# Moving two transposes from the matrix engine to DMA in a quantized adaptive-FFN kernel

### What does this kernel compute?

```python
# x: (16, 512, 512) fp32; w: (16, 8); W_base: (512, 512); As: (8, 16, 512); Bs: (8, 512, 16); rhs: (512, 512)
out = jnp.einsum('btc,oc->bto', x, W_base) + b_base
h = jnp.einsum('btc,erc->bter', x, As)
lora = jnp.einsum('bter,eor,be->bto', h, Bs, w)
lhs = out + lora * 2.0

lhs_scale = max(absmax over the last axis, 1e-12) / 127      # per token
rhs_scale = max(absmax over axis 0, 1e-12) / 127             # per output column
q_lhs = clip(round(lhs / lhs_scale), -127, 127).astype(int8)
q_rhs = clip(round(rhs / rhs_scale), -127, 127).astype(int8)
acc = dot_general(q_lhs, q_rhs, int32)
result = x + acc.astype(float32) * lhs_scale * rhs_scale
```

### What does the change do?

The four TensorE transposes per tile and the copy of their result by ScalarE are gone. ScalarE rounds into `q_mag`, a second ScalarE instruction subtracts the constant and writes bf16 integers `q`, and a DMA transpose issued from the sync engine writes them to `q_t`. The FFN weights' integers are transposed in the same way. The integer product of a tile comes four tiles after its first product instead of two. The four PSUM banks this needs for `y_ps` come from `t_ps`. All repeated loads are issued from ScalarE's queue, with the residual in halves; stores and transposes are issued from the sync engine's. In the beginning the first effective weight stays in PSUM, the first tile's product is made of three fp32r matmuls per chunk like the others instead of one in fp32, and the warm-up is six matmuls instead of eight. The order of work on VectorE, ScalarE and GpSimd is new, and the casts of batch 1's tokens that VectorE did are ScalarE's.

```diff
...
         y_inv = sb("y_inv", [P, NT])
-        q = sb("q", [P, 2, O])
-        q_t = sb("q_t", [P, 2, KO, P], bf16)
+        q_mag = sb("q_mag", [P, 2, O])
+        q = sb("q", [P, NT, O], bf16)
+        q_t = sb("q_t", [P, NT, KO, P], bf16)
         z = sb("z", [P, 2, N])
         w_ps = [pb(f"w_ps{i}", [P, O]) for i in range(2)]
-        y_ps = [pb(f"y_ps{i}", [P, O]) for i in range(2)]
-        t_ps = [pb(f"t_ps{i}", [P, O]) for i in range(2)]
+        y_ps = [pb(f"y_ps{i}", [P, O]) for i in range(NT)]
         z_ps = [pb(f"z_ps{i}", [P, N]) for i in range(2)]
+        first_ps = [y_ps[2], y_ps[3], z_ps[0], z_ps[1]]
...
+            def turn(j):
+                t = j % NT
+                sp.wait_ge(q_set, j + 1)
+                wait(sp, z_mm, j - NT + 1)
+                sp.dma_start_transpose(q_t[:, t], q[:, t]).then_inc(q_t_in[t], 16)
...
+            for j in range(TILES):
+                turn(j)
+                if j == 0:
+                    for n in range(NB):
+                        sp.wait_ge(f_int_set, n + 1)
+                        sp.dma_start_transpose(f_q[:, :, n * P:(n + 1) * P], f_int[:, n]).then_inc(f_q_in, 16)
+                if j >= 5 and j % 2 == 1:
+                    store_two(j - 4)
...
             def first_fold(k):
-                wait(pe, w_eff_set, k - 1)
-                nc.tensor.matmul(w_ps[k % 2][:], a_chunk(a_gated, 0, k), b_raw[:],
+                nc.tensor.matmul(first_ps[k][:], a_chunk(a_gated, 0, k), b_raw[:],
                                  start=True, stop=True).then_inc(folded, 1)
...
-            def first_product_chunk(k):
-                pe.wait_ge(w_eff_set, k + 1)
-                mm = nc.tensor.matmul(y_ps[0][:], xt[:, 0, k, 0:P], w_first[:, k],
-                                      start=(k == 0), stop=(k == KC - 1))
...
-            def transposes(j, t):
-                wait(pe, q_set, j + 1)
-                wait(pe, q_t_set, j - 1)
-                to = t_ps[t % 2][:].bitcast(bf16)
-                for k in range(KO):
-                    tr = nc.tensor.transpose(to[:, k * P:(k + 1) * P], halves(q[:, t % 2])[:, k * P:(k + 1) * P],
-                                             ident_bf[:])
-                tr.then_inc(q_transposed, 1)
...
-                wait(pe, q_t_set, j + 1)
+            def int8_product(j, b, t):
+                wait(pe, q_t_in[t], 16 * b + 16)
                 wait(pe, z_set, j - 1)
                 for k in range(KO):
-                    mm = nc.tensor.matmul(z_ps[t % 2][:], q_t[:, t % 2, k], f_q[:, k],
+                    mm = nc.tensor.matmul(z_ps[t % 2][:], q_t[:, t, k], f_q[:, k],
                                           start=(k == 0), stop=(k == KO - 1))
                 mm.then_inc(z_mm, 1)
...
+                nc.tensor.matmul(y_ps[0][:], warm[:, 0:P], warm[:], start=True, stop=True)
             pe.wait_ge(a_gated_set, 1)
             pe.wait_ge(b_in, 16)
-            for k in range(3):
+            for k in range(KC):
                 first_fold(k)
-            pe.wait_ge(xt_first_in[0], 16)
-            first_product_chunk(0)
-            first_fold(3)
-            for k in range(1, KC):
-                first_product_chunk(k)
...
-                            if first and n == 3:
+                            if t == 0:
+                                wait(pe, a_hi_set, b + 1)
+                                wait(pe, a_lo_set, b + 1)
+                            if first and n == 0:
+                                pe.wait_ge(b_lo_set, 1)
+                            fold(NT * b + NT + t, 1 - s, t, not (first and n < 2))
+                        if first and n == 3:
+                            spread_ffn_scale()
+                        if not (first and s == 0):
+                            if first and n == 4:
+                                pe.wait_ge(f_q_in, 16 * NB)
                                 pe.wait_ge(f_scale_set, 1)
-                            transposes(j - 1, (t - 1) % NT)
-                        if first and n == 3:
-                            pe.wait_ge(f_q_set, 2)
-                            int8_product(0, 0)
-                        if not (first and n < 3 or last and n == PT - 2):
-                            int8_product(j - 2, (t - 2) % NT)
+                            int8_product(j - NT, b - 1, t)
+                        product(j, b, s, t, first and s == 0)
             pairs(pe, pair)
-            int8_product(TILES - 2, NT - 2)
-            transposes(TILES - 1, NT - 1)
-            pe.wait_ge(q_t_set, TILES)
+            for t in range(NT - 1):
+                int8_product(TILES - NT + t, B - 1, t)
+            pe.wait_ge(q_t_in[NT - 1], 16 * B)
             for h in range(2):
                 for k in range(KO):
...
-                nc.scalar.activation(q[:, t % 2], y_ps[t % 2][:], ACT.Copy, bias=MAGIC + Q_OFF,
-                                     scale=y_inv[:, t:t + 1]).then_inc(q_set, 1)
-            def take_transposed(j, t):
-                wait(act, q_transposed, j + 1)
-                wait(act, z_mm, j - 1)
-                nc.scalar.activation(q_t[:, t % 2].rearrange("p k c -> p (k c)"),
-                                     t_ps[t % 2][:].bitcast(i16)[:, 0:O], ACT.Copy,
-                                     bias=-Q_OFF).then_inc(q_t_set, 1)
...
+            def integers(j, b, t):
+                wait(act, q_mag_set, j + 1)
+                wait(act, q_t_in[t], 16 * b)
+                nc.scalar.activation(q[:, t], q_mag[:, t % 2], ACT.Copy, bias=-MAGIC).then_inc(q_set, 1)
...
+            def load_xt(b, s):
+                wait(act, xt_hi_set, NT * b - NT)
+                wait(act, xt_lo_set, NT * b - NT)
+                act.dma_start(xt[:, s], x_t[bass.ds(b, 1)].rearrange("b (p k) t -> (b p) k t", k=KC)
+                              ).then_inc(xt_in[s], 16)
+            def load_x(b, s, h):
+                wait(act, out_set, NT * b - 2 * NT + H * (h + 1))
+                act.dma_start(x_res[:, s, h * H:(h + 1) * H], x_half(b, h)).then_inc(x_in[2 * s + h], 16)
+            act.dma_start(b_raw[:], lora_b).then_inc(b_in, 16)
+            for t in range(2):
+                act.dma_start(xt[:, 0, :, t * P:(t + 1) * P], first_tile(t)).then_inc(xt_first_in[t], 16)
...
                         if first and n == 0:
-                            quantize(0, 0)
-                        if not (first and n <= 1):
-                            quantize(j - 1, (t - 1) % NT)
+                            first_tokens_hi(2)
+                            first_tokens_hi(3)
                         if not (last and s == 1):
+                            tokens_hi(i + s, j + NT, 1 - s, t)
                             weights_hi(j + NT, 1 - s, t)
-                        if not (last and s == 1 or first and s == 0):
-                            tokens_hi(i + s, 1 - s, t)
-                        if not (first and n == 0):
-                            take_transposed(j - 1, (t - 1) % NT)
-                        if first and n == 1:
-                            quantize_ffn_weights()
                         if t == 1 and not last:
                             gated_a_hi(b + 2, s)
-                        if first and n == 2:
-                            take_ffn_weights()
+                        if first and n == 1:
+                            round_ffn_weights()
+                        if first and n == 3:
+                            take_ffn_scale()
+                        if t == (2 if first and s == 0 else 0) and not last:
+                            load_xt(b + 2, s)
+                        if t == 0 and not (first and s == 0):
+                            load_x(b, s, 1)
+                        if t == 2 and not (last and s == 1):
+                            load_x(b + 1, 1 - s, 0)
...
             def first_weights_lo(k):
                 dve.wait_ge(w_hi_set, k + 1)
-                nc.vector.tensor_tensor(w_lo[:, 0, k], w_first[:, k], w_hi[:, 0, k].bitcast(fp32),
+                nc.vector.tensor_tensor(w_lo[:, 0, k], first_ps[k][:], w_hi[:, 0, k].bitcast(fp32),
...
             def pair(i, first, last):
                 for s in range(2):
                     b = 2 * i + s
+                    folds = not (last and s == 1)
                     for t in range(NT):
                         j = NT * b + t
                         n = NT * s + t
+                        p = (t - 1) % NT
                         if first and n == 0:
+                            weights(NT, 0)
                             ffn_max(0)
-                            rows(0, 0)
-                            weights(NT, 0)
-                            ffn_max(1)
                             weights_lo(NT, 1, 0)
-                            ffn_max(2)
-                            weights(NT + 1, 1)
-                            ffn_max(3)
+                            for m in range(1, NB):
+                                ffn_max(m)
                             ffn_scales()
```

(149 more changed lines are left out.)

136 lines of the change are left out of this document (60 added, 76 removed).

### Where does the old version spend its time?

One profiled execution on the slowest core, in us unless ns is written; L12 is line 12 of the kernel. 1 busy time (PEld: TensorE's weight loads), 2 busy tenths in 40 slices (PEclk: granted clock), 3 DMA queues, 4 the chain that ended last, 5 costly groups with the idle time before them and its releaser, 6 DMA issues.

```text
span 312.0 us, 5104 instructions
## 1 busy us (share of the span) xinstructions
PE 301.4 (97%) x1494; PEld 216.2 (69%) x1494; DVE 252.6 (81%) x479; ACT 161.9 (52%) x274; POOL 181.2 (58%) x150
## 2 busy tenths in 40 slices
PE   7989999999999999999999999999999999999992
PEld 2465677777777777777777777777777777777751
DVE  1898898888878888887888888788878878887664
ACT  3447465555646554564655456465545646554340
POOL 3425576674665667466566746656584665656314
PEclk9999999999999999999999999999999999999998
DMA  6993315528091542809164270916538091514213
GB/s 159 341 392 151 138 67 187 220 84 321 1 333 70 197 206 84 319 0 326 78 207 196 85 318 0 334 69 191 212 91 312 0 336 67 203 69 160 109 67 137
DMA packets 13353, 53.34 MB, mean 171 GB/s; under 512 B 1440, under 2 KB 3744, under 8 KB 9376
## 3 DMA queue, kind: packets, MB, share of 16 engines
q1 hardware_dynamic: 13344, 53.23, 47.1%
HBM read 36.45 MB, written 16.78 MB: 171 GB/s over the span
## 4 chain that ended last, share of the span: by engine, by line
PE 90%; DVE 5%; DMA 1%; ACT 1%; issue 1%; SPq 0%; DVEq 0%
PE y_ps L258 18%; PE y_ps L261 18%; PE y_ps L264 18%; PE z_ps L284 17%; PE t_ps L276 5%; PE w_ps L231 4%; PE w_ps L233 4%; PE w_ps L232 4%; PE w_ps L224 2%; DMA b_raw<-lora_b_dram 1%; DVE w_lo L470 1%; DVE y_max L487 1%; DVE y_ps L485 1%; DVE f_max L506 1%; ACT q L391 0%
## 5 line engine op out<-in xcount | busy, mean ns | idle before, releaser
L600 POOL TENSOR_TENSOR xt_lo<-xt,xt_hi 128x512 fp32r<-128x512 f32 x60 | 77.0, 1284 | 99.5 <-ACT xt_hi L386 95.5
L258 PE MATMUL y_ps<-w_hi,xt_hi 128*128 128x512 f32 x252 | 99.0, 393 | 0.0
L261 PE MATMUL y_ps<-w_lo,xt_hi 128*128 128x512 f32 x252 | 98.4, 391 | 0.0
L264 PE MATMUL y_ps<-w_hi,xt_lo 128*128 128x512 f32 x252 | 98.3, 390 | 0.0
L609 POOL TENSOR_TENSOR out_sb<-z,x_res 128x512 f32<-128x512 f32 x63 | 80.8, 1285 | 11.7 <-DVE z L500 11.7
L391 ACT ACTIVATE q<-y_ps,y_inv 128x512 f32<-128x512 f32 x64 | 44.1, 690 | 60.9 <-DVE y_inv L493 60.7
L485 DVE TENSOR_TENSOR y_ps<-y_ps,bias_all 128x512 f32<-128x512 f32 x64 | 44.7, 698 | 37.2 <-PE y_ps L264 37.2
L397 ACT ACTIVATE q_t<-t_ps 128x512 bf16<-128x512 int16 x64 | 38.2, 597 | 67.4 <-PE t_ps L276 67.4
L284 PE MATMUL z_ps<-f_q,q_t 128*128 128x512 bf16 x252 | 64.5, 379 | 0.7 <-DVE z L500 0.7
L258 PEld LDWEIGHTS y_ps<-w_hi,xt_hi 128*128 128x128 f32 x252 | 47.3, 188 | 10.7
L261 PEld LDWEIGHTS y_ps<-w_lo,xt_hi 128*128 128x128 f32 x252 | 47.3, 188 | 10.6
(11 more groups left out here) (49 smaller groups left out, 195.2 us busy)
## 6 DMA issues: line engine op xcount, KB each, us to landing
x_res<-x_in_dram SPq DMA_DIRECT2D x16, 1024.0 KB, 6.1
xt<-x_t_dram SPq DMA_DIRECT2D x15, 1024.0 KB, 7.1
out_dram<-out_sb SPq DMA_DIRECT2D x30, 512.0 KB, 3.1
w_base<-w_base_t_dram SPq DMA_DIRECT2D x4, 256.0 KB, 6.1
xt<-x_t_dram SPq DMA_DIRECT2D x4, 256.0 KB, 6.9
f_raw<-ffn_w_t_dram SPq DMA_DIRECT2D x4, 256.0 KB, 7.3
out_dram<-out_sb SPq DMA_DIRECT2D x3, 256.0 KB, 2.6
a_raw<-lora_a_dram SPq DMA_DIRECT2D x1, 256.0 KB, 2.8
```

The costliest lines, as they stand in the source:

```text
L258: nc.tensor.matmul(ps[:], hi, w_hi[:, s, k], start=(k == 0), stop=False)
L261: nc.tensor.matmul(ps[:], hi, w_lo[:, s, k], start=False, stop=False)
L264: mm = nc.tensor.matmul(ps[:], lo, w_hi[:, s, k], start=False, stop=(k == KC - 1))
L600: nc.gpsimd.tensor_tensor(xt_lo[:, s, k], xt[:, s, k], xt_hi[:, s, k].bitcast(fp32), ALU.subtract).then_inc(xt_lo_set, 1)
```

### How fast was the old version?

| what | value |
|---|---|
| time, median of three runs | 312.98 us |
| span of the profiled execution | 312.0 us (that execution's own time is not listed separately) |
| TensorE matmul busy | 301.4 us (97% of the span), 1494 instructions |
| TensorE weight load busy (overlaps) | 216.2 us (69%) |
| VectorE busy | 252.6 us (81%) |
| ScalarE busy | 161.9 us (52%) |
| GpSimd busy | 181.2 us (58%) |
| DMA | 53.34 MB, mean 171 GB/s, packets 47.1% of 16 engines' span |
| chain that ended last | TensorE 90%, VectorE 5%, DMA 1%, ScalarE 1% |

### Faster or slower?

Faster: a run takes 0.83% less time than it did.

The kernel after takes 310.6 us (median of 20 runs, 309.41 to 313.66), the kernel before 313.44 us (20 runs, 312.02 to 314.74) in the same comparison. The ratio is 0.9917, 95% interval 0.9898 to 0.9935: 0.8% faster, where 295.6 us had been forecast.

The account below looks back on a forecast made before the run. TensorE was taken to bound the kernel, busy 301.4 of 312.0 us. The sum was 312.98 - 15.1 (tiles) - 2.3 and - 1.5 (beginning) + 1.5 (end) = 295.6 us, range 292 to 306.

Parts of the forecast that it names:

- four transposes of 0.24 us leave every tile, and nothing else limits it: Steady part: TensorE loses four transposes, 0.24 us a tile, so a tile falls from 4.54 to 4.30 us.
- 15.1 us, over all 63 tiles: Steady part: the total saving on TensorE, 63 times 0.24 us.
- the room that was forecast: Steady part: VectorE needs 3.95 us a tile, under 4.30; ScalarE has over a microsecond a tile to spare.
- The forecast's way to a slower kernel: Sync queue: transposes at 3.5 us each plus half a 3.1 us store make 5.05 us a tile; slower 0.19.
- 348 us: Whole kernel if the sync queue sets the pace: 63 tiles of 5.05 us with the same two ends.
- a gain of 3.8 us: Beginning: FFN weight transposes and short waits gone, about 2.3 us; second tile's product about 1.5 us earlier through fp32r.
- 2.5 to 4 us for a transpose to land: End: DMA transpose latency of 2.5 to 4 us, judged by a 512 KB store landing in 3.1 us.
- 1 to 2.5 us more for the end: End: 4.76 us from last first product to last integer product grows by 1 to 2.5 us; 1.5 in the sum.
- 4.30: Steady part: the forecast tile time in us, 4.54 less the 0.24 of four transposes.

### Why was the prediction wrong?

- **Direction.** Faster was right: 0.8%, not the 5.6% forecast.
- **What the steady tile gives.** The step "four transposes of 0.24 us leave every tile, and nothing else limits it" was right in kind and nearly in size. The tile went from 4.54 to 4.33 us, 0.21 us less. With four such transposes put back the tile took 4.57 us and the kernel 324.77 us. From the sixth of the 64 tiles to the last first product the trace is 11.3 us shorter: 58 tiles at 0.21 us, less one integer product (0.9 us) that the change moves into this stretch. The forecast had counted 15.1 us, over all 63 tiles. VectorE and ScalarE had the room that was forecast, and DMA transposes did not hold the steady part: between 124 and 200 us of the kernel after they landed in 2.4 us (median). The forecast's way to a slower kernel, transposes that complete one after another at more than a tile's time throughout, did not come about. Its 348 us was also a slip: 63 tiles of 5.05 us and the ends of the kernel before give 345 us.
- **The beginning: the step that failed.** The prediction put it down as a gain of 3.8 us, since TensorE's transposes of the FFN weights and some short waits were to vanish and the second tile to start earlier. The second tile did start 1.9 us earlier. But the sixth tile started 7.45 us later than before. The prediction added up TensorE's own work there and did not follow who feeds it in the new order of the other engines.
- **Main cause.** In the new beginning TensorE idles four times between 18 and 39 us, for 11.25 us together, mainly because the FFN weights are prepared late and their preparation stands ahead of what TensorE needs next; its first integer product starts at 39.3 us instead of 31.7. With that preparation left out altogether the kernel took 303.36 us, 7.2 us less than the 310.6 of the change, and its sixth tile started at 38.34 us instead of 46.15. The first of the four waits, 2.33 us, is not the preparation's: ScalarE stands at the cast of batch 1's tokens until their load lands at 18.6 us, with the cast of a weight that is ready behind it. It is still 1.7 us with the preparation left out.
- **Order against DMA.** Both contribute. With nothing but the positions of casts and roundings in the programs of ScalarE and VectorE changed, and all DMA transposes kept, it took 306.17 us, so 4.4 us were order. With further positions changed it took 307.12 us with the FFN weights transposed by DMA and 304.68 us with them on TensorE, so in that order their DMA transposes cost 2.4 us in the medians (the intervals of the ratios, 0.9765 to 0.9834 and 0.9682 to 0.9798, overlap). These occupy the sync queue for 5.4 us, and the tiles' own transposes stand behind them.
- **A wait is not a price.** With the integer products reading a constant tile, TensorE no longer waited 4.32 us for the transposed FFN weights, and there was no gain (309.25 to 314.69 us in four runs): waits for the column scales (3.0 us) and for a tile's integers (3.1 us) took its place.
- **The clock.** After the idle time the integer product and first product of one tile took 5.51 us where the next took 3.62. The granted clock was 0.50 of full speed between 34 and 42 us, its level of 1.2 GHz. Matmuls on constants in the idle time kept the clock full, yet the kernel took 310.32 us: TensorE then waited 1.84 us for a tile's integers, whose transpose had been issued at 39.56 us beside loads of 1 MB and 512 KB and took 10.10 us to land.
- **The end.** The forecast had put 2.5 to 4 us for a transpose to land and 1 to 2.5 us more for the end. The last integer product starts 5.9 us after the last first product instead of 4.8, so 1.2 us later, behind a wait of 2.08 us for the last transpose. The rest of the end got 0.6 us shorter, which the forecast did not have, so that 0.6 us more is left.
- **What stays open.** 303.36 us without any preparation is still 7.8 us over the forecast. Most of this is in the beginning too: the sixth tile starts at 38.34 us, where 38.70 less the forecast gain of 3.8 us and less 0.24 us for each tile before it would be some 34 us. There stand the wait for a first transpose that took 6.2 us to land (2.2 us), the 1.7 us wait for a folded weight's remainder, 0.9 us whose releaser the trace doesn't show, and a stretch at the lowered clock. A tile of 4.33 us instead of 4.30 is 1.7 us over 58 tiles. No run isolated the loads that share the DMA engines with the first transposes; that these loads make them land late is read from the traces and not shown by a run.

### What carries over to other kernels?

Where one engine bounds the steady part, a saving there comes through nearly in full (0.21 of 0.24 us a tile here), but it is counted from the tile at which the steady part begins: for the beginning, follow each engine's program in order and ask when every operand is there. Work that is done once (weight preparation) should not stand in an in-order program ahead of a cast the bounding engine needs, nor in a queue ahead of the transfers of the first tiles. A cast whose load is still under way should not stand ahead of one whose operand is ready. Before a wait is given its length as a price, look at what would be waited for next.

### What did the runs show of the hardware?

- A DMA transpose of 128x512 bf16 (128 KB) from SBUF to SBUF occupies the sync queue for 1.2 us and landed in 2.4 us (median between 124 and 200 us). A plain 128 KB store of the same kernel landed in 2.2 us, a 512 KB one in 2.9. In the window 36 to 48 us of the kernel after, the transpose issued at 37.54 us landed in 2.5 us. ScalarE's queue then issued a 1 MB load at 39.27 us and a 512 KB load at 39.64, and the transposes issued at 39.39 and 43.8 us took 10.1 and 6.0 us. The landing times there, minimum, median and maximum:

```profile
DMA to landing us min/median/max: 2.5/6.0/10.1
```

- The Trainium skill, page "Advanced Engine Details and Errata", section "X-Bar Transpose (TRN2)", says that transpose DMAs on TRN2 are as fast as regular ones; in landing time this case agrees at 128 KB (2.4 us against 2.2 for a plain store). In time of the DMA engines it does not. From the two pages (13,353 packets at 47.2% of 312.0 us, 52,506 at 64.6% of 308.7 us), an estimate is 0.8 us of all 16 engines for one transpose, against 0.4 us for 128 KB of the kernel before's traffic. The page "DMA: Bandwidth & Descriptors" of the Trainium skill, section "Issuing engines are not separate DMA queues", says that DMAs issued by different engines run on the same 16 DMA engines and interleave; the slower landing of the sync queue's transposes beside ScalarE's loads fits this.
- With the transposes the packets went from 13,353 to 52,506 and the bytes from 53.34 to 62.27 MB; between 48 and 124 us the DMA engines' share rose from 0.47 at 172 GB/s to 0.64 at 203 GB/s, so 18% more bytes took 36% more time.
- TensorE's granted clock stood at half between 34 and 42 us of the kernel after (0.50 in that window), after idle times of 3.55 and 4.32 us with one fold between them, and stayed full in the same place when filler matmuls ran there.
